# An attention and expert kernel: the experts' weights spread over the partitions by DMAs in place of matmuls, and the work of three engines put in another order

**Profile.** The page is one execution under the profiler, slowest core; times in us unless marked ns, Lnnn a source line. Parts: engine busy times, 40 slices in busy tenths (PEclk is TensorE's granted clock), DMA queues, the critical chain, the costliest instruction groups (busy, mean ns, idle before and its releaser), DMA issues.

```text
span 1142.9 us, 18909 instructions
## 1 busy us (share of the span) xinstructions
PE 1109.3 (97%) x6107; PEld 926.3 (81%) x6107; DVE 958.0 (84%) x1939; ACT 687.9 (60%) x1111; POOL 691.3 (60%) x561
## 2 busy tenths in 40 slices
PE   4889999999999999999999999999999999999998
PEld 4778788887888888788887888888788888878876
DVE  6678888988889888888988888798888988887877
ACT  2336565666656656665666656566665656666564
POOL 6244665747657484755748566584765748476673
PEclk7899999999999999999999999999999999999999
DMA  8732714436362443625235361443636243350000
GB/s 170 135 72 38 60 30 49 39 54 58 47 52 29 52 45 47 65 38 49 34 54 51 46 64 26 51 38 56 56 47 50 32 56 40 48 46 11 1 10 10
DMA packets 131200, 55.97 MB, mean 49 GB/s; under 512 B 84384, under 2 KB 129824, under 8 KB 131104
## 3 DMA queue, kind: packets, MB, share of 16 engines
q1 hardware_dynamic: 129760, 53.18, 38.7%
q0 software_dynamic: 768, 1.07, 0.9%
q10 hardware_dynamic: 576, 0.52, 0.3%
HBM read 12.78 MB, written 4.19 MB: 15 GB/s over the span
## 4 chain that ended last, share of the span: by engine, by line
PE 89%; DVE 5%; SPq 2%; issue 2%; POOL 1%; DMA 1%; ACT 1%; DVEq 0%; POOLq 0%
PE p_u L933 11%; PE p_y L933 10%; PE p_u L935 10%; PE p_u L934 10%; PE p_y L935 10%; PE p_y L934 10%; PE p_m L1064 9%; PE p_s L1043 5%; PE p_s L1025 4%; PE p_y L1115 2%; PE p_t L939 2%; SPq L336 2%; PE p_t L935 1%; PE p_t L934 1%; PE p_t L933 1%
## 5 line engine op out<-in xcount | busy, mean ns | idle before, releaser
L525 POOL TENSOR_TENSOR h_lo<-h_full,h_hi 128x512 fp32r<-128x512 f32 x256 | 342.1, 1344 | 256.5 <-DVE h_hi L894 246.9
L616 ACT ACTIVATE h_full<-p_u 128x512 f32<-128x512 f32 x512 | 306.8, 599 | 309.1 <-PE p_u L935 298.0
L897 DVE TENSOR_TENSOR h_lo<-h_full,h_hi 128x512 fp32r<-128x512 f32 x256 | 225.0, 884 | 48.0 <-ACT h_hi L621 44.5
L933 PE MATMUL p_u<-x_hi,up_hi 128*128 128x512 f32 x512 | 215.6, 421 | 1.3 <-ACT h_hi L621 1.3
L933 PE MATMUL p_y<-h_hi,dn_hi 128*128 128x512 f32 x512 | 205.4, 401 | 1.7 <-POOL h_lo L525 0.6
L935 PE MATMUL p_u<-x_hi,up_lo 128*128 128x512 f32 x512 | 202.0, 395 | 0.0
L935 PE MATMUL p_y<-h_hi,dn_lo 128*128 128x512 f32 x512 | 201.8, 394 | 0.0
L934 PE MATMUL p_u<-x_lo,up_hi 128*128 128x512 f32 x512 | 201.4, 393 | 0.0
L934 PE MATMUL p_y<-h_lo,dn_hi 128*128 128x512 f32 x512 | 201.1, 393 | 0.0
L894 DVE CAST h_hi<-h_full 128x512 fp32r<-128x512 f32 x272 | 159.8, 588 | 22.3 <-ACT h_full L616 18.8
L621 ACT ACTIVATE h_hi<-p_u 128x512 fp32r<-128x512 f32 x240 | 143.1, 596 | 0.0
(11 more groups left out here) (153 smaller groups left out, 1618.3 us busy)
## 6 DMA issues: line engine op xcount, KB each, us to landing
k_rows<-k_hi SPq DMA_DIRECT2D x124, 64.0 KB
k_rows<-k_lo SPq DMA_DIRECT2D x124, 64.0 KB
q_rows<-q_hi SPq DMA_DIRECT2D x120, 64.0 KB
q_rows<-q_lo SPq DMA_DIRECT2D x120, 64.0 KB
x_in<-in_x_dram SPq DMA_DIRECT2D x16, 256.0 KB, 9.4
c_in<-in_ctx_dram SPq DMA_DIRECT2D x16, 256.0 KB, 9.2
v_rows<-v_sb SPq DMA_DIRECT2D x64, 64.0 KB, 5.5
out_dram<-c_in SPq DMA_DIRECT2D x16, 256.0 KB, 6.9
```

The lines of the kernel that those rows point to most:

```text
L525: nc.gpsimd.tensor_tensor(h_lo[:, slot % NH, :], h_full[:, slot % NH, :], f32(h_hi[:, slot % NH, :]), ALU.subtract).then_inc(h_lo_pool, 1)
L616: nc.scalar.activation(h_full[:, slot % NH, :], p_u[:, slot % 2, :], ACT.Gelu_apprx_tanh).then_inc(h_full_ready, 1)
L897: nc.vector.tensor_tensor(h_lo[:, slot % NH, :], h_full[:, slot % NH, :], f32(h_hi[:, slot % NH, :]), ALU.subtract).then_inc(h_lo_dve, 1)
L933: nc.tensor.matmul(out, lhs_hi, rhs_hi, start=start, stop=False)
```

**Timings so far.**

- median of 3 runs: 1149.01 us (1144.27 to 1154.07)
- the profiled execution: 1144.68 us, span 1142.9 us
- PE, matmul: busy 1109.3 us, 97% of the span
- VectorE (DVE): 958.0 us, 84%
- ScalarE (ACT): 687.9 us, 60%
- GpSimd (POOL): 691.3 us, 60%
- mean granted TensorE clock: 0.987
- DMA: 55.97 MB, queue of SyncE 38.7% of 16 engines' span

**Task.**

```python
# x, ctx: (128, 64, 128) float32
def xattn(q, k, v, Wq, Wk, Wv):
    qp, kp, vp = (relu(einsum('bnd,od->bno', a, W)) for a, W in ((q, Wq), (k, Wk), (v, Wv)))
    A = softmax(8 ** -0.5 * einsum('bqhd,bkhd->bhqk', heads(qp), heads(kp)))     # 16 heads
    return einsum('bhqk,bkhd->bqhd', A, heads(vp)).reshape(B, N, 128)

def ffn(x, router_w, up_w, down_w):
    w = softmax(einsum('bsd,de->bse', x, router_w))                # 8 experts
    topk_weights, topk_indices = top_k(w, 4)
    topk_weights = topk_weights / sum(topk_weights, -1)
    h = gelu(einsum('bsd,edh->bseh', x, up_w))                     # 512 hidden units
    expert_outputs = einsum('bseh,ehd->bsed', h, down_w)
    return sum(topk_weights * take(expert_outputs, topk_indices))

x = x + xattn(layernorm(x), ctx, ctx, Wq, Wk, Wv)
out = x + ffn(layernorm(x), router_w, up_w, down_w)
```

**Change tried.** The matmul with `pick`, the ScalarE copy and the `pick` tensor itself (made by GpSimd and VectorE at the start) go. Once the turned weights are in `wT`, SyncE stores them to DRAM (8 x 512 floats) and after that landed loads each expert's row of 2 KB broadcast to 128 partitions (256 KB written) into one of two `wb` buffers. SyncE issues the loads of experts 0 and 1, ScalarE those of 2 to 7, when the product that last used the buffer is done. The weights are no longer split into halves. VectorE multiplies the output of expert e at slot 4e + 9 in place of 4e + 7 (slot 12 for expert 1), and GpSimd adds two slots later too. High halves of slots 9, 11, 19, 21 and 23 move from VectorE to ScalarE. The first normalisation's scaling moves to between two copies of slot 12, the low half of slot 18 behind the moments. In the first groups `keep_busy` issues a few more transposes. The diff, cut to what acts (renumbered waits left out in part):

```diff
-    ACT_HI = [slot for slot in range(0, U, 2) if slot != EXP]
+    ACT_HI = [slot for slot in range(U) if slot % 2 == 0 and slot != EXP or slot in (NORM1, NORM1 + 2, NORM2 + 1, NORM2 + 3, NORM2 + 5)]
     DVE_HI = [slot for slot in range(U) if slot not in ACT_HI]
...
         x2_lo = sb("x2_lo", [P, 2, TOK], F32R)
-        wT = sb("wT", [P, TOK], F32R)
+        wT = sb("wT", [E, TOK])
+        w_dram = nc.dram_tensor("w_dram", [2, E, TOK], F32).ap()
...
                     if not begun(g):
-                        sp.wait_ge(pick_ready, 1)
+                        sp.wait_ge(w_turned, 1)
                         for e, end, raw in raw_down():
...
+            def spread_weight(g, odd, e):
+                if begun(g):
+                    sp.wait_ge(prod_ready, E * g + e - 1)
+                sp.dma_start(wb[:, e % 2, :], w_dram[odd, e:e + 1, :].broadcast_to([P, TOK])).then_inc(wb_loaded[e % 2], 16)
             def experts(g, odd, slot):
+                if slot == W_TURN + 2:
+                    sp.wait_ge(wT_ready, g + 1)
+                    sp.dma_start(w_dram[odd], wT[:]).then_inc(w_stored, 16)
+                    sp.wait_ge(w_stored, 16 * (g + 1))
+                    spread_weight(g, odd, 0)
+                    spread_weight(g, odd, 1)
                 if slot == OUT + 1 and begun(g):
...
             nc.gpsimd.memset(f32(k_rows[:]), 0.0).then_inc(k_zeroed, 1)
...
             def front(g, odd, slot):
-                if slot == NORM1:
+                if slot == (NORM1 + 1 if begun(g, 2) else NORM1):
                     inv_root(g, 0)
...
                     pool.wait_ge(v_zeroed, 1 + 2 * PAIRS)
-                    sel = raw_pick().rearrange("p (e m) -> p e m", e=E)
-                    nc.gpsimd.memset(sel, 0.0).then_inc(pool_const, 1)
-                    pool.wait_ge(pool_const, 6)
-                    nc.gpsimd.affine_select(out=sel, in_=sel, compare_op=ALU.not_equal, fill=1.0, base=0,
-                                            pattern=[[-1, E], [0, P]], channel_multiplier=1).then_inc(pool_const, 1)
-                    pool.wait_ge(pool_const, 7)
-                    nc.gpsimd.affine_select(out=sel, in_=sel, compare_op=ALU.not_equal, fill=1.0, base=-E,
-                                            pattern=[[-1, E], [0, P]], channel_multiplier=1).then_inc(pool_const, 1)
                 if g == 0 and slot == Q_OUT + 1 or g == 1 and slot == K_MOVE:
...
             def experts(g, odd, slot):
-                if slot in (0, CH) and begun(g):
+                if slot in (2, CH + 2) and begun(g):
                     add(g - 1, E - 2 + slot // CH)
-                if slot % CH == 0 and slot // CH >= 3:
+                if slot % CH == 2 and slot // CH >= 3:
                     add(g, slot // CH - 2)
...
-            def spread_weight(g, e):
-                act.wait_ge(wb_made, E * g + e + 1)
-                if e or begun(g):
-                    act.wait_ge(prod_ready, E * g + e)
-                nc.scalar.copy(wb[:], p_y[:, (e + 1) % 2, :]).then_inc(wb_ready, 1)
+            def spread_weight(g, odd, e):
+                act.wait_ge(prod_ready, E * g + e - 1)
+                act.dma_start(wb[:, e % 2, :], w_dram[odd, e:e + 1, :].broadcast_to([P, TOK])).then_inc(wb_loaded[e % 2], 16)
             def experts(g, odd, slot):
-                if slot % CH == 2:
-                    if slot > CH:
-                        spread_weight(g, slot // CH - 1)
-                    elif begun(g):
-                        spread_weight(g - 1, E - 1)
+                if slot % CH == 3 and slot // CH >= 2:
+                    spread_weight(g, odd, slot // CH)
                 if slot == W_TURN + 1:
+                    if begun(g):
+                        act.wait_ge(w_stored, 16 * g)
                     act.wait_ge(wT_turned, g + 1)
-                    nc.scalar.copy(wT[0:2 * E, :], p_m[0:2 * E, :]).then_inc(wT_ready, 1)
+                    nc.scalar.copy(wT[:], p_m[0:E, :]).then_inc(wT_ready, 1)
                 act.wait_ge(up_done, U * g + slot + 1)
...
             def drain(g):
-                spread_weight(g - 1, E - 1)
+                pass
...
             nc.vector.memset(f32(q_rows[:]), 0.0).then_inc(zeroed, 1)
+            dve.wait_ge(zeroed, 1)
...
                 nc.vector.tensor_tensor(r_both[:, 1], r_raw[:], f32(r_both[:, 0]), ALU.subtract).then_inc(w_split_done, 1)
-                nc.vector.memset(f32(wT[:]), 0.0).then_inc(zeroed, 1)
-                dve.wait_ge(pool_const, 8)
-                nc.vector.tensor_copy(pick[:].rearrange("p e m -> p (e m)"), raw_pick()).then_inc(pick_ready, 1)
...
                     split_router()
-                if slot == XN1:
-                    if begun(g, 2):
-                        dve.wait_ge(x2_turned, g - 1)
-                    elif begun(g):
+                if slot == XN1 and not begun(g, 2):
+                    if begun(g):
...
+            def low_half(g, slot):
+                dve.wait_ge(h_full_ready, U * g + slot + 1)
+                high_done(dve, g, slot)
+                nc.vector.tensor_tensor(h_lo[:, slot % NH, :], h_full[:, slot % NH, :], f32(h_hi[:, slot % NH, :]),
+                                        ALU.subtract).then_inc(h_lo_dve, 1)
             def back(g, odd, slot, beside):
...
                     turned_out(g, 0)
+                    if begun(g) and beside:
+                        dve.wait_ge(x2_turned, g)
+                        normalise(g + 1, 0, x_in[:, 1 - odd])
                     turned_out(g, 1)
...
                     dve.wait_ge(dn_split, 5)
-                    dve.wait_ge(pick_ready, 1)
-                    dve.wait_ge(zeroed, 2)
                 if NORM2 - PAIRS < slot < NORM2 or slot == NORM2:
...
                     spreads(g, 1)
+                    if begun(g):
+                        low_half(g - 1, slot)
                 if slot == NORM2 + 1:
...
                     dve.wait_ge(powers, PAIRS * (g + 1))
-                    dve.wait_ge(route_step, 6 * g + 2)
+                    dve.wait_ge(route_step, 5 * g + 2)
...
                                                    op0=ALU.is_lt, op1=ALU.mult).then_inc(route_step, 1)
-                    dve.wait_ge(route_step, 6 * g + 3)
+                    dve.wait_ge(route_step, 5 * g + 3)
                     nc.vector.tensor_reduce(w_sum[:], w_sel[:], AX.X, ALU.add).then_inc(route_step, 1)
-                    dve.wait_ge(route_step, 6 * g + 4)
+                    dve.wait_ge(route_step, 5 * g + 4)
                     nc.vector.reciprocal(w_inv[:], w_sum[:]).then_inc(route_step, 1)
-                    dve.wait_ge(route_step, 6 * g + 5)
+                    dve.wait_ge(route_step, 5 * g + 5)
                     nc.vector.tensor_tensor(w_norm[:], w_sel[:], w_inv[:].unsqueeze(2).broadcast_to([P, PAIRS, E]),
-                                            ALU.mult).then_inc(route_step, 1)
-                    dve.wait_ge(route_step, 6 * g + 6)
-                    nc.vector.tensor_copy(w_round[:], w_norm[:]).then_inc(round_done, 1)
-                    dve.wait_ge(round_done, g + 1)
-                    nc.vector.tensor_copy(w_split[:, :, 0, :], f32(w_round[:]))
-                    nc.vector.tensor_tensor(w_split[:, :, 1, :], w_norm[:], f32(w_round[:]), ALU.subtract).then_inc(weights_ready, 1)
+                                            ALU.mult).then_inc(weights_ready, 1)
...
                 dve.wait_ge(down_done, U * g + CH * (e + 1))
-                dve.wait_ge(wb_ready, E * g + e + 1)
+                dve.wait_ge(wb_loaded[e % 2], 16 * (E // 2 * g + e // 2 + 1))
                 if e >= 2:
...
                     dve.wait_ge(acc_ready, (E - 1) * g)
-                nc.vector.tensor_tensor(prod[:, e % 2, :], p_y[:, e % 2, :], wb[:], ALU.mult).then_inc(prod_ready, 1)
+                nc.vector.tensor_tensor(prod[:, e % 2, :], p_y[:, e % 2, :], wb[:, e % 2, :], ALU.mult).then_inc(prod_ready, 1)
...
                 first = not begun(g)
-                if slot % CH == 3:
-                    if slot > CH:
-                        weigh(g, slot // CH - 1)
+                if slot == EXP:
+                    weigh(g, 1)
+                elif slot % CH == 1 and slot != EXP + 1:
+                    if slot > 2 * CH:
+                        weigh(g, slot // CH - 2)
                     elif not first:
-                        weigh(g - 1, E - 1)
-                dve.wait_ge(h_full_ready, U * g + slot + 1)
+                        weigh(g - 1, E - 2 + slot // CH)
                 if slot in DVE_HI:
+                    dve.wait_ge(h_full_ready, U * g + slot + 1)
                     if slot >= NH or not first:
...
                     nc.vector.tensor_copy(h_hi[:, slot % NH, :], h_full[:, slot % NH, :]).then_inc(h_hi_dve, 1)
-                if slot in DVE_LOW:
-                    high_done(dve, g, slot)
-                    nc.vector.tensor_tensor(h_lo[:, slot % NH, :], h_full[:, slot % NH, :], f32(h_hi[:, slot % NH, :]),
```

(45 more changed lines are left out.)

**Outcome.** New time over old: 1.0116, so slower.

| | before | after |
|---|---|---|
| median | 1148.97 us (6 runs) | 1163.28 us (6 runs, 1156.64 to 1171.28) |
| ratio to before | 1 | 1.0116, 95% interval 1.0073 to 1.0159 |
| span of the profiled execution | 1142.9 us | 1165.3 us |
| mean granted TensorE clock | 0.987 | 0.971 |
| PE / DVE / ACT busy | 1109.3 / 958.0 / 687.9 us | 1094.0 / 905.8 / 657.0 us |

The account below looks back on a forecast made before the run. TensorE (PE) was taken as the bound: 29.4 us of matmuls and 2 us at the start, together about 31 us off 1149, less 2 us for DMA, a gain of about 29. Predicted 1119 us, range 1108 to 1139.

Parts of the forecast that it names:

- what leaves TensorE's queue: Steady groups: 128 matmuls with the selecting matrix go, at 0.23 us between starts, taking 29.4 us off.
- as long as nothing else gets in: Condition on TensorE's saving: work leaving its queue shortens the time only if nothing else fills the place.
- the loads themselves are in time: Broadcast loads in each group: first pair stalls VectorE 0 to 1.5 us, later loads have over 8 us.
- the first pair: Tightest loads: row there at about 563 to 566, VectorE asks at about 565, stall 0 to 1.5 us.
- the forecast's way to end slower: Loads queue behind moves, 2 to 3 us late; PE idles 4 us per group, about 1182 us; slower 0.07.
- the price of the added traffic, 2 us in all: DMA, 2 MB more per group: 2 us allowed in all for load stalls, including later loads meeting query moves.
- a DMA share of 1.28: Where queries move: the DMA share rises to 1.28, and later loads with over 8 us meet these moves.
- 2 us back at the start: Start: selecting matrix no longer made; 2 us of PE's 11.0 us wait return, the rest hangs on loads and moves.

**Why the prediction was wrong.**

**The main cause.** The kernel got slower because the broadcast loads of the weights share the DMA engines with the moves of the queries to other partitions, which the next group's scores wait for. These 16 moves landed 26.3 us after the first was issued in place of 23.8 (medians), and TensorE, with less work on the way, was there after 23.8 in place of 25.2. So it waited in nearly every group, and behind most of the longer waits its clock fell to half.

With the loads of experts 2 to 7 cut from 128 partitions to 8 (the weights of the other partitions left out) the moves landed after 24.2 us and the kernel took 1125.97 us, against 1151.76 for the kernel before in the same session and 1163.28 for the change as it was. With the loads whole, TensorE waited for the moved queries 36.0 us in 14 waits and the clock averaged 0.971; with them small, 10.0 us in 10 waits and 0.985. The two spans (1165.3 and 1121.6 us) differ by 43.7 us. Of this, 6.9 us lie ahead of the steady loop (its first scores came at 80.21 and 73.33 us), where both kernels do the same and no weight is loaded: the loads have no part in it. In the loop, from its first scores to the first of the last group, 965.98 and 929.53 us, the difference is 36.5 us. Its waits make 21.2 of it (28.9 against 7.7). The clock was at its lower level for 39 us against 10, which makes up to 14 more at half speed (an upper bound, as TensorE also idles in such stretches).

**Right: what leaves TensorE's queue.** The forecast took 128 matmuls off at 0.23 us, the distance between starts, 29.4 us. With the small loads the kernel came to 25.8 us under the kernel before (1151.76 to 1125.97), and that with 10 us of waits left. Groups with no wait at either end took 65.73 and 65.81 us in place of 67.72. The gain was real, and the change as a whole gave it all back. What the forecast left out is that the same gain brings TensorE sooner to what it needs next. It said that the gain holds "as long as nothing else gets in"; TensorE now came to the scores 1.4 us sooner after the first move, and the moves had just 1.4 us of margin in the middle case. Even with the small loads TensorE waited for them 0.3 to 0.9 us in most groups.

**Right: the loads themselves are in time.** The forecast feared for the first pair. The loads that SyncE issues, of experts 0 and 1, landed in a median of 3.2 us, those of ScalarE in 6.8, and VectorE waited for none of them. For that reason the forecast's way to end slower, loads that arrive late and stall VectorE, was the wrong one too: the loads didn't suffer, they made others suffer.

**Wrong: the price of the added traffic, 2 us in all.** This is the step that failed. It asked only when the new transfers land, not what stands behind them on the same engines. The forecast even quoted a DMA share of 1.28 for the moves of the queries, and read it as a danger to the loads. That stretch (544 to 547 us) holds only the end of such moves, with the loads of x and the context and the moves of the values beside it; over most of another such move (590 to 607 us) the share was 0.55. In the trace of before, the last of the moves landed 23.8 us after the first was issued (22.3 to 24.3 in 13 of 14 groups), and TensorE came to the scores that need them after 25.2. It showed no wait there, so nothing in the table of waits warned. The whole loads made the 23.8 into 26.3. Most of this shows already at the issuing: SyncE had issued the last move after 17.2 us in place of 15.3 (medians). In one group the slowest pair of issues took 3.46 us, in one of the kernel before 2.44.

The Trainium skill, DMA: Bandwidth & Descriptors, "Queues, rings and completion order", says that each DMA engine takes turns between the queues that have work for it, and that SyncE's and ScalarE's queues sit on the same 16 engines. The trace agrees in what it can show: the loads went out on ScalarE's queue, 25.70 MB of packets, and the moves on SyncE's landed 2.5 us later beside them.

That it is the overlap with these moves, and not the bytes as such, was shown by the kernel in which the loads of experts 4 to 7, which run beside them, were small and those of 2 and 3 whole: 1128.74 us, 2.8 from the one with all six small, where a third of the six loads' cost would have been 12. That it isn't only an earlier TensorE was shown by putting 128 matmuls of the same size back: 1166.02 us, 22.3 us of waits, 1.34% over the kernel before (0.4 to 2.28%), though TensorE was at the scores only after 24.5 us.

**Missing: the clock behind a wait.** The forecast had no term for it. After a wait of 2.84 us the granted clock was 0.50 over 3 us and 0.55 over 3 more, and matmuls started 0.43 us apart in place of 0.23. The next scores came 68.42 us later with no wait of their own. A group of 67.72 us less eight matmuls of 0.23 would be 65.88, so about 2.5 us are the clock's. The group ahead of it took 71.55 us, 5.7 over the 65.88: 2.84 were its wait, and about 2.8 the clock behind the wait of 3.25 us at its start. When 24 useless transposes per group filled the wait, the mean clock rose to 0.988 and the time fell to 1152.81 us, 0.19% over the kernel before, with the moves as late as ever (26.4 us). The Trainium skill, TensorE: Matmul & The Clock Gate, "Part 1: The HAM clock gate", says that the throttled state is the default and activity releases it. The trace agrees where the clock fell, behind idle stretches of TensorE, and was 1.00 again 7 us after the scores began.

**Wrong: 2 us back at the start.** TensorE's wait of 11.0 us there was 11.1 after. The first scores of the steady loop came at 80.21 us in place of 72.11, with 7.08 us of wait for moves, though no weight is loaded that early. These 8.1 us are over a third of the 22.4 between the two profiled spans. In the four kernels with a part of the change altered they came at 73.33 to 77.95, so 80.21 is a late case, but all came later than before the change. Why the moves of this group vary so much was not found.

**The order of the work** on VectorE, ScalarE and GpSimd was not tried alone. In both traces the moves of the queries are issued 11.3 us after TensorE starts to turn x, so it didn't make them late against TensorE's own work.

**What to carry to other kernels.**

Before adding transfers, look for those that something waits for with no visible wait: measure from their first issue to their last landing and to their user, and ask how much of that is margin. Taking work off TensorE uses up the same margin from the other side. A table of waits shows only margins that are already gone. Price a new wait on TensorE at its own length and at up to as much again for the clock behind it (here 28.9 us of waits in the loop, and at most 19 for 39 us at half the clock); if the wait can't be removed, useless matmuls in it can still pay. Here the traffic would have to be kept out of the stretch in which the queries move.

**What was not expected of the hardware.**

How much clock a wait costs is not read from its length. Behind a wait of 2.84 us the clock was at half for some 7 us. Behind a longer one, of 3.26 us, the scores themselves still ran at the full rate, and the clock fell only then, for about 3 us:

```profile
424.87 1.08 PE L1022 MATMUL p_s<-k_rows,q_rows 128*128 128x128 f32 x8 [3.26 <-DMA q_rows<-q_lo]
...
424.00:427.00 3.00, 2.13 (x12) 1.95 (x13) 1.73 (x3) 0.00 (x1) 2.20 (x2) 0.88 0.83 152
427.00:430.00 3.00, 3.00 (x13) 2.21 (x13) 0.22 (x1) 1.17 (x3) 1.59 (x2) 0.56 0.18 23
430.00:433.00 3.00, 3.00 (x17) 2.42 (x16) 2.15 (x3) 2.45 (x5) 0.23 (x1) 1.00 0.03 5
```

Behind a wait of 2.63 us it didn't fall at all:

```profile
908.97 1.08 PE L1022 MATMUL p_s<-k_rows,q_rows 128*128 128x128 f32 x8 [2.63 <-DMA q_rows<-q_lo]
...
909.00:912.00 3.00, 2.94 (x18) 2.23 (x18) 1.69 (x3) 1.08 (x2) 2.46 (x2) 1.00 0.70 126
912.00:915.00 3.00, 2.18 (x12) 1.89 (x13) 0.86 (x2) 1.49 (x3) 1.28 (x2) 1.00 0.05 9
```

The same moves of queries also took unequal times from group to group with the same loads beside them: 24.0 to 27.0 us in 13 groups of the steady loop and 16.7 in one, so the waits went from none to 3.26 us. The kernel before has such an exception too, 19.2 us among 22.3 to 24.3.
